# A graph network on one core: contiguous row stores, masks and key counts on ScalarE, a short tail

### What is the reference?

```python
def _genconv(h, edge_attr, src, dst, w1, b1, g1, bb1, w2, b2, t):
    msg = relu(h[src] + edge_attr) + 1e-7
    m = msg * t
    seg_max = segment_max(m, dst)
    ex = exp(m - seg_max[dst])
    alpha = ex / (segment_sum(ex, dst)[dst] + 1e-16)
    out = h + segment_sum(msg * alpha, dst)
    z = relu(layernorm(out @ w1 + b1, g1, bb1))
    return z @ w2 + b2

h = x @ enc_node_w + enc_node_b
e = edge_attr @ enc_edge_w + enc_edge_b
h = _genconv(h, e, ...)                          # layer 0
for i in 1, 2, 3:
    h = h + _genconv(relu(layernorm(h)), e, ...)
y = layernorm(x + relu(layernorm(h)))
```

### What does the change do?

The chunks become 49 of 1024 columns and five of 512, 512, 256, 128 and 128; for these five the numerator of the chunk before runs ahead of the running maximum. The 0/255 mask of a bank and its five bit planes are made by ScalarE (an absolute difference, then five rectifications) and no longer by VectorE; so are the two counts per key row, with a sign function and an accumulated sum. The row table is laid out by block, partition and group of 32 columns, so a chunk is stored by one transfer in which a partition's 32 blocks are one piece of 8 KB; a node's 64 features then stand in two places, and two gathers per node tile fetch them.

```diff
-NCH = -(-COLS // CH)
+NBLK = -(-COLS // CH)
+TAIL = [512, 512, 256, 128, 128]
+WIDTHS = [CH] * ((COLS - sum(TAIL)) // CH) + TAIL
+STARTS = [sum(WIDTHS[:_c]) for _c in range(len(WIDTHS))]
+NCH = len(WIDTHS)
+SLIM = NCH - len(TAIL)
...
-    rows_by_chunk = rows_table[0:BOUNDARY_ROW, :].rearrange("(c b i h) (f e) -> c (h f) i b e", c=NCH, i=SQ, h=HALVES, f=FB)
+    rows_by_block = rows_table[0:BOUNDARY_ROW, :].rearrange("(c p b) e -> c p (b e)", c=NBLK, p=P)
...
+            def store_rows(layer, c):
+                g = layer * NCH + c
+                blk, at = block_of(c)
+                n = (CH - at if layer == 0 and c == NCH - 1 else width(c)) // SQ
+                sp.wait_ge(rows_ready, g + 1)
+                sp.dma_start(rows_by_block[blk, :, at * 2:at * 2 + n * 2 * SQ],
+                             rows[g % 2][:, 0:n].rearrange("i b q j -> i (b q j)")).then_inc(stored[g % 2], 16)
...
-                    for a in range(NSTORE if c < NCH - 1 else NSTORE // 2):
-                        sp.dma_start(rows_by_chunk[c, a, :, 0:n, :],
-                                     rows[g % 2][a * SQ:(a + 1) * SQ, 0:n].rearrange("i b q j -> i b (q j)")).then_inc(stored[g % 2], 16)
...
+                    store_rows(layer, c)
...
-                        pool.indirect_dma_start(out=agg[:, t, :], out_offset=None, in_=rows_table,
-                                                in_offset=bass.IndirectOffsetOnAxis(ap=pos_i[:, t:t + 1], axis=0))\
-                            .then_inc(agg_gathered[i], 16)
+                        for f in range(FB):
+                            pool.indirect_dma_start(out=agg[:, t, f * 2 * SQ:(f + 1) * 2 * SQ], out_offset=None, in_=rows_table,
+                                                    in_offset=bass.IndirectOffsetOnAxis(ap=pos_i[:, f, t:t + 1], axis=0))\
+                                .then_inc(agg_gathered[i], 16)
...
+            def spread_lanes(n, ks):
+                if ks[0] == 0:
+                    act.wait_ge(bits_landed[n % 2], 16 * (n // 2 + 1))
+                    if n > 0:
+                        act.wait_ge(spread, GB * n)
+                    nc.scalar.activation(lane_miss, lane_bytes[n % 2], ACT.Abs, bias=lane_off[:, :]).then_inc(off_lane, 1)
+                    act.wait_ge(off_lane, n + 1)
+                    if n > 0:
+                        act.wait_ge(built, n * PIECES_1H)
+                for k in ks:
+                    nc.scalar.activation(lane_bits[:, k * BW:(k + 1) * BW].bitcast(u8), lane_miss, ACT.Relu,
+                                         bias=bit_value[:, k:k + 1], scale=-float(4 << k)).then_inc(spread, 1)
+
+            def count_keys(i):
...
+                nc.scalar.activation(junk[:, :], key_rows[i % KEY_SLOTS], ACT.Sign, scale=-1.0, bias=query_under[:, i:i + 1],
+                                     accum_out=cnt_eq[:, i:i + 1]).then_inc(counted_under, 1)
+                act.wait_ge(counted_under, i + 1)
+                nc.scalar.activation(junk[:, :], key_rows[i % KEY_SLOTS], ACT.Sign, scale=-1.0, bias=query_over[:, i:i + 1],
+                                     accum_out=cnt_le[:, i:i + 1]).then_inc(keys_counted, 1)
...
                     messages(layer, c)
+                    n = one_hot_bank(layer, c + 3)
+                    building = n is not None and built_in(layer, n)
+                    if building:
+                        spread_lanes(n, range(0, 2))
                     exponents(layer, c)
+                    if building:
+                        spread_lanes(n, range(2, GB))
                     if c < NCH - 1:
                         penalties(layer, c + 1)
+                    if layer == 0 and c in PREP_CHUNKS:
+                        count_keys(c - PREP_CHUNKS[0])
...
             def softmax_sums(layer, c):
-                if c == NCH - 1:
+                if c >= SLIM:
                     numerator_sums(layer, c - 1)
                 running_max(layer, c)
                 if c == NCH - 1:
                     ends_maxima(layer)
-                if 0 < c < NCH - 1:
+                if 0 < c < SLIM:
                     numerator_sums(layer, c - 1)
                 denominator_sums(layer, c)
...
-            def build_masks(n):
-                dve.wait_ge(bits_landed[n % 2], 16 * (n // 2 + 1))
-                d = Steps(build_steps, 2 * n)
-                d.link(v.tensor_scalar(lane_mask.bitcast(u8), lane_bytes[n % 2], node_f[:, 0:1], 255.0, ALU.is_equal, ALU.mult))
-                d.link(v.tensor_tensor(lane_bits.rearrange("p (k c) -> p k c", k=GB),
-                                       lane_mask.bitcast(i32).unsqueeze(1).broadcast_to([P, GB, BW]),
-                                       bit_words[:, :].unsqueeze(2).broadcast_to([P, GB, BW]), ALU.bitwise_and))
-
...
-            def count_keys(i):
-                dve.wait_ge(keys_gathered[i % KEY_SLOTS], 16 * (i // KEY_SLOTS + 1))
-                if i > 0:
-                    dve.wait_ge(keys_counted, i)
-                v.tensor_scalar(junk[:, :], key_rows[i % KEY_SLOTS], query[:, i:i + 1], None, ALU.is_le, ALU.add,
-                                accum_out=cnt_le[:, i:i + 1]).then_inc(counted_le, 1)
-                dve.wait_ge(counted_le, i + 1)
-                v.tensor_scalar(junk[:, :], key_rows[i % KEY_SLOTS], query[:, i:i + 1], None, ALU.is_equal, ALU.add,
-                                accum_out=cnt_eq[:, i:i + 1]).then_inc(keys_counted, 1)
...
-                        build_masks(n)
                         build_part(layer, n, 0)
...
-                        if c in PREP_CHUNKS:
-                            count_keys(c - PREP_CHUNKS[0])
```

More of the change, by code:

```diff
@@ L21 @@
 FB = F // SQ
-NSTORE = P // SQ
 EA = -(-EDGES // HALVES)
@@ L29 @@
 SKIP = (COLS - EA) // P
-BOUNDARY_ROW = NCH * CH * HALVES
-ZERO_ROW = BOUNDARY_ROW + 1
-TABLE_ROWS = BOUNDARY_ROW + 2
+BLOCK_ROWS = P * NSQ
+FB_STEP = SQ * NSQ
+BOUNDARY_ROW = NBLK * BLOCK_ROWS
+ZERO_ROW = BOUNDARY_ROW + FB
+TABLE_ROWS = ZERO_ROW + FB
 EPS_MSG = 1e-7
@@ L60, in width @@
 def width(c):
-    return min(CH, COLS - c * CH)
+    return WIDTHS[c]
 def tiles(c):
@@ L94, in part_of, with block_of @@
     return 0 if i < SPLIT else 1
+def block_of(c):
+    return STARTS[c] // CH, STARTS[c] % CH
 def keep_chunks(b):
@@ L104 @@
     GATHERS_UP_TO.append((GATHERS_UP_TO[_g - SLOTS] if _g >= SLOTS else 0) + HALVES * (gathered_tiles(_g // NCH, _c) - first_tile(_c)))
-assert NCH % SLOTS == 0 and NT % GB == 0 and SUB * P == NB1H * BANK_COLS
+assert sum(WIDTHS) == COLS and NCH % SLOTS == 0 and NCH % 2 == 0 and NT % GB == 0 and SUB * P == NB1H * BANK_COLS
 assert all(tiles(c) == KT and c >= 3 for c in CHOSEN)
@@ L158, in gnn_kernel @@
         scale_of = sb("scale_of", [P, NT])
-        bit_words = sb("bit_words", [P, GB], i32)
-        idx = sb("idx", [P, NCH * KT * HALVES], i32)
+        bit_value = sb("bit_value", [P, GB])
+        lane_off = sb("lane_off", [P, 1])
+        idx = sb("idx", [P, NBLK * KT * HALVES], i32)
         attr = slots("attr", SLOTS, [P, CH])
@@ L199, in gnn_kernel @@
         lane_bits = shared[:, (PIECES_1H + 1) * BW:(PIECES_1H + 1 + GB) * BW].bitcast(i32)
-        lane_mask = shared[:, (PIECES_1H + 1 + GB) * BW:(PIECES_1H + 2 + GB) * BW]
+        lane_miss = shared[:, (PIECES_1H + 1 + GB) * BW:(PIECES_1H + 2 + GB) * BW].bitcast(u8)
         node_in = slots("node_in", 2, [P, TG, F])
@@ L224, in gnn_kernel @@
         junk = sb("junk", [P, RC], u8)
+        query_under, query_over = sb("query_under", [P, NT]), sb("query_over", [P, NT])
         sign = sb("sign", [P, 1])
@@ L242, in gnn_kernel @@
         to_end = sb("to_end", [P, NT])
-        pos_i = sb("pos_i", [P, NT], i32)
+        pos_i = sb("pos_i", [P, FB, NT], i32)
+        pos_n = sb("pos_n", [P, NT], i32)
+        digit_i = sb("digit_i", [P, 3, NT], i32)
+        digit_f = sb("digit_f", [P, 3, NT])
         X = [ctx.enter_context(nc.psum_tensor(f"X{s}", [P, CH], f32)) for s in range(XS)]
@@ L261, in gnn_kernel @@
         banks_landed, bits_steps, bits_ready, bits_stored = sem("banks_landed"), sem("bits_steps"), sem("bits_ready"), sem("bits_stored")
-        bits_landed, build_steps, built = sems("bits_landed", 2), sem("build_steps"), sem("built")
+        bits_landed, off_lane, spread, built = sems("bits_landed", 2), sem("off_lane"), sem("spread"), sem("built")
         used, hot_stored, hot_landed = sem("used"), sems("hot_stored", len(PARTS)), sems("hot_landed", len(PARTS))
@@ L267, in gnn_kernel @@
         rows_found, keys_gathered = sem("rows_found"), sems("keys_gathered", KEY_SLOTS)
-        keys_counted, counted_le, pos_ready = sem("keys_counted"), sem("counted_le"), sem("pos_ready")
+        keys_counted, counted_under, pos_ready = sem("keys_counted"), sem("counted_under"), sem("pos_ready")
         centred, weights_ready = sem("centred"), sem("weights_ready")
@@ L314, in load_attr @@
                 c = g % NCH
-                sp.dma_start(attr[g % SLOTS][:, 0:width(c)], attr_t[c * P:(c + 1) * P, 0:width(c)])\
```

(95 more changed lines are left out.)

2 lines of the change are left out of this document (1 added, 1 removed).

### Where does the old version spend its time?

How to read it: one execution, slowest core, us unless ns; L and a number is a source line. 1 busy time by engine, 2 the same in 40 slices (tenths; PEclk the granted TensorE clock), 3 DMA queues, 4 the chain that set the end, 5 groups by cost and what they waited for, 6 DMA issues and landing times.

```text
span 4540.9 us, 44196 instructions
## 1 busy us (share of the span) xinstructions
PE 2870.6 (63%) x16632; PEld 1384.2 (30%) x16632; DVE 2910.9 (64%) x2828; ACT 1532.7 (34%) x1870; POOL 2531.1 (56%) x2621
## 2 busy tenths in 40 slices
PE   3566666665437777777435777777743677777763
PEld 2223233332313333333222333333331233333322
DVE  6578889788436666666653666666664466666675
ACT  2223333333223333333322333333332233333343
POOL 6565666564365555555345555566526555555542
PEclk6678778787568888788666888888855788888875
DMA  5577777786237777777524777777633577777752
GB/s 155 151 196 203 190 213 217 198 218 164 60 99 196 198 198 198 198 198 197 116 80 113 198 198 198 197 198 199 184 75 101 148 197 198 189 195 194 203 147 45
DMA packets 1038197, 774.19 MB, mean 170 GB/s; under 512 B 912795, under 2 KB 931744, under 8 KB 1014369
## 3 DMA queue, kind: packets, MB, share of 16 engines
q1 hardware_dynamic: 928048, 445.38, 40.4%
q10 hardware_dynamic: 25120, 227.42, 13.7%
q0 software_dynamic: 84816, 98.59, 9.5%
HBM read 478.68 MB, written 292.44 MB: 170 GB/s over the span
## 4 chain that ended last, share of the span: by engine, by line
PE 42%; issue 25%; DVE 12%; another core or an unknown queue 7%; ACT 6%; POOL 4%; DMA 3%; ACTq 0%; SPq 0%; POOLq 0%; DVEq 0%
PE X L522 33%; PE X L505 5%; POOL gath L464 4%; DVE decay L831 2%; PE X L532 2%; DMA one_hot<-one_hot_dram 2%; DVE state_all L846 1%; DVE X L836 1%; DVE state_all L862 1%; ACT X L633 1%; ACT msg L631 1%; DVE rows_all L817 1%; DVE one_hot L932 1%; ACT decay L643 1%
## 5 line engine op out<-in xcount | busy, mean ns | idle before, releaser
L464 POOL DMA_INDIRECT gath<-z_table,idx x2488 | 2411.6, 969 | 1636.0 <-issue 757.5
L522 PE MATMUL X<-one_hot,z_parts 128*64 128x512 fp8e5 x13800 | 2114.5, 424 | 1094.0 <-issue 985.3
L522 PEld LDWEIGHTS X<-one_hot,z_parts 128*64 128x64 bf16 x13800 | 941.9, 120 | 2270.8 <-issue 1687.8
L829 DVE TENSOR_TENSOR decay<-decay,top 128x1 f32<-128x1 f32 x204 | 32.2, 158 | 1389.0 <-ACT X L633 1291.7
L631 ACT ACTIVATE msg<-X,edge_bias 128x1024 f32<-128x1024 f32 (+1 forms) x204 | 225.3, 1104 | 1793.5 <-remote 1105.2
L643 ACT ACTIVATE decay<-X 128x1024 f32<-128x1024 f32 (+1 forms) x204 | 207.1, 1015 | 959.2 <-DVE X L836 642.0
L817 DVE STREAM_TRANSPOSE rows_all<-state_all 128x1024 f32<-128x1024 f32 (+1 forms) x408 | 501.7, 1230 | 7.1
L846 DVE TENSOR_TENSOR_SCAN state_all<-decay,state_all,X 128x1024 f32<-128x1024 f32 (+1 forms) x204 | 466.2, 2285 | 24.5 <-ACT X L648 20.6
L831 DVE TENSOR_TENSOR_SCAN decay<-X,decay 128x1023 f32<-128x1023 f32 (+1 forms) x204 | 474.6, 2327 | 7.3
L862 DVE TENSOR_TENSOR_SCAN state_all<-decay,state_all,X 128x1024 f32<-128x1024 f32 (+1 forms) x204 | 466.0, 2284 | 0.0
L505 PE MATMUL X<-attr,enc_edge 128*128 128x512 f32 x808 | 434.3, 658 | 36.0 <-issue 24.1
(11 more groups left out here) (150 smaller groups left out, 1075.2 us busy)
## 6 DMA issues: line engine op xcount, KB each, us to landing
rows_table<-rows_all SPq DMA_DIRECT2D x802, 256.0 KB
one_hot<-one_hot_dram ACTq DMA_DIRECT2D x69, 1920.0 KB
attr<-attr_t SPq DMA_DIRECT2D x200, 512.0 KB
one_hot<-one_hot_dram ACTq DMA_DIRECT2D x69, 1280.0 KB
one_hot_dram<-one_hot SPq DMA_DIRECT2D x23, 1920.0 KB
gath<-z_table,idx POOLq DMA_INDIRECT x2488
one_hot_dram<-one_hot SPq DMA_DIRECT2D x23, 1280.0 KB
keep<-keep_dram SPq DMA_DIRECT2D x200, 128.0 KB
```

Of the source, the lines that this page charges most:

```text
L464: pool.indirect_dma_start(out=gath[s][:, n * F:(n + 1) * F], out_offset=None, in_=z_table, in_offset=bass.IndirectOffsetOnAxis(ap=idx[:, c ...
L522: last = nc.tensor.matmul(x[h * F:(h + 1) * F, BANK:CH], z_parts[:, i * GB + k, third, :], one_hot[:, i, k, h * BANK:(h + 1) * BANK], star ...
```

### How fast was the old version?

| what | value |
|---|---|
| time of the profiled execution | 4543.04 us |
| span of its trace | 4540.9 us |
| busy: TensorE, VectorE, ScalarE, GpSimd | 63%, 64%, 34%, 56% |
| VectorE busy 700 to 1000 us (layer 0); 1400 to 2000 (layer 1) | 260.5 of 300; 375.3 of 600 |
| ScalarE busy in the same stretches | 109.9 of 300; 220.8 of 600 |
| chain that ended last: TensorE, "issue", VectorE | 42%, 25%, 12% |
| chain that ended last: waits for loads of one-hot banks | 2% |
| row stores: issues, KB each | 802 of 256.0 KB (most) |
| wait for the last row store of layer 0, from 1145.28 us | 6.36 us |
| first source gather of layer 1 | starts at 1223.74 us |

### Faster or slower?

Run time went up by 1.7%.

The kernel after takes 4626.44 us (median of ten runs, 4602.95 to 4650.06) against 4549.54 us before (ten runs): ratio 1.0171, 95% interval 1.0146 to 1.0197. It is slower by some 77 us where 75 us less were forecast.

A forecast was written before the change was run, and what follows sets the result against it. The prediction took VectorE to set the first layer's pace around the one-hot banks, with TensorE waiting for it. It summed 4550 - 70 - 35 + 30 to about 4475 us, range 4390 to 4570.

The forecast's parts named there:

- The second gather costs 8 us a layer: Node stages: the new last gather lands near 1217 us against VectorE's last node group at 1209.2; about 30 us in four layers.
- Layer 0 gives 70 us: First layer: about 105 us of VectorE mask and key-count work moves to ScalarE, saving 70 us.
- Two thirds of the way to the pace of layers 1 to 3: Layer 0's chunks, 21.2 us each, were expected to come about that far towards 18.75 us: 70 us saved.
- The larger store pieces give 35 us: Row stores: 8 KB pieces cut rows from 26% to 12% of DMA time; 35 us of one-hot load waits saved, layers 1 to 3.
- The five short last chunks give nothing net: Chunk tail: added VectorE scans and ScalarE round trips cost as much as a smaller last store gives back.
- The strongest way to slower: Layer 0 and load waits set by TensorE's issue gaps, no relief, 31 us of gathers per layer in full: about 4660 us.
- The chance of slower: Whole kernel: probability 0.14 that the change makes it slower, against 0.80 faster and 0.06 same.

### Why was the prediction wrong?

The main cause, first. The new table keeps a node's 64 features in two places, so GpSimd issues 50 gathers per layer instead of 25, each 1.25 us after the last whatever its size (median 944 ns busy with 512 bytes per partition, 945 ns with 256). The network that uses the rows stands nearly still until the gathers end: TensorE did 46 matmuls in the 30.0 us of the first layer's 25 gathers before, and the same 46 in the 61.4 us of the 50 after. So the added gathering stands in full on the path, four times 31 us, with 2 to 4 us more behind it in each layer. Put alone into the kernel before, the second gather took it from 4533.5 to 4673.8 us (+3.0%); taken alone out of the kernel after, by fetching one piece of 512 bytes (which is not the whole row of that node), it left 4483.0 us, 1.1% faster than before. Together that is +1.9%, and the change measured +1.7%.

From issue to landing a gather took 2.5 us with 512 bytes per partition (median before) and 3.2 us with 256, where the profile gives it: half the bytes were no faster. The page "DMA: Bandwidth & Descriptors" of the Trainium skill (section "Anatomy of one DMA — SWDGE (gpsimd) path") puts about 2.0 us of such a transfer into a fixed part that does not depend on its size; that half the bytes were no faster agrees with it, while the 2.5 and 3.2 us measured lie above its figure.

- **The second gather costs 8 us a layer, 30 us in all: this step failed.** The prediction set the landing of the new last gather (1217 us) against VectorE's last node group (1209.2 us), as though each group went through as soon as its rows were there. But before, VectorE began four of its seven groups only after the gathers had ended at 1182.4 us, and not because it was busy: it worked 7.6 us of the 30.0 that the gathers took. The sum missed by some 110 us here: the runs show 140. The trace before could have told: 41 us from the last gather to the next layer, in each layer, and two waits of 8 us on its chain that nothing in the profile explained, with the fourth group's first step (the reciprocal, L1020) behind them:

```profile
1168.52 8.28 another core or an unknown queue
...
1179.23 8.11 another core or an unknown queue
1190.22 1.75 DVE shared L1020
```

- **Layer 0 gives 70 us: too much, as far as the traces go.** With only masks and key counts moved to ScalarE the kernel ran at 0.990 of the time before, about 46 us less (14 to 78, which does not exclude 70). But from the first source gather to the first fetch of node rows, layer 0 took 1083.5 to 1122.5 us in the six traced kernels with this work on ScalarE, and 1129.3 and 1134.0 us in the two without: 7 to 50 us less. TensorE's wait for VectorE's builds fell, as argued, from 72.5 to 24.3 us in the stretch from 300 to 1000 us, but its "issue" waits grew from 146.2 to 179.7 us. Two thirds of the way to the pace of layers 1 to 3 was a guess that no row bore out, and by that pace (2.45 us less a chunk, 51 chunks) it would have been 83 us and not 70.
- **The larger store pieces give 35 us: about the right size, but not by the wait that was named.** The share of the first queue fell from 40.4% to 27.5%, near the 14 points that the estimate took off. Layers 1 to 3 became 30 us shorter in the traces when 8 KB pieces took the place of 256-byte ones and all else but the fetched rows stayed; the medians show 10 us. The saving was to come out of TensorE's waits for loads of one-hot banks. The traces put only 3.6 us of its waits in these layers down to them with small pieces, and 11.8 us with large ones; what fell, from 704.5 to 637.2 us, was its idle time before one-hot matmuls with no visible cause. How the smaller share comes to help is not shown.
- **The five short last chunks give nothing net: so in the medians, a little in the traces.** With masks on ScalarE, 256-byte pieces and one gather, the kernel took 4495.8 us without them and 4493.4 with them (0.990 and 0.989 of the kernel before). In the traces of the two, layers 1 to 3 took 3078.9 and 3064.0 us to their first node gathers, and 49 and 39.5 us of that, in each layer, from the last source gather on.
- **The strongest way to slower that the prediction named** (the 31 us of gathers in full, nothing of the relief: 4660 us) had the cost that came true, without a reason for it; 4550 and four times 31 make 4674. The measured 4626 us is that with part of the relief back. In the trace of the kernel with 8 KB pieces and one gather, 8 us of this relief came from layer 0 and 49 from layers 1 to 3, the reverse of the forecast's weights. The chance of slower was set too low, since the chain's "another core or an unknown queue" in the node stage was not followed up.

Settled is that the second gather costs this, and that the network follows loads which are not gathers by index: with 50 plain loads of fixed rows issued by SyncE it was done 19.8 us after the last one and the kernel took 4448.5 us; with 50 issued by GpSimd, TensorE did 81 matmuls in the 27.2 us that they took, and the kernel took 4413.0 us. Open is what in the gathers holds TensorE's results back; matmul ends are modelled in the profile, so whether the result or only its signal is late cannot be told.

### What carries over to other kernels?

A layout that makes a store cheaper has a reader: count the reader's transfers, above all gathers by index, whose price here was per issue and not per byte. Before a longer stage is priced by when its last piece lands, look whether its consumer really ran beside it: the time from the last transfer to the consumer's end (41 us here, for a tail of one small group) tells. A wait without a visible releaser that recurs in each layer is part of the price.

### What did the runs show of the hardware that was not expected?

While GpSimd issued gathers by index, ScalarE and VectorE took up TensorE's results 14 to 37 us after the matmuls' ends (near 1132, 1133 and 1139 us, taken up at 1145.95, 1162.79 and 1176.09), having stood idle for 10.0, 14.4 and 28.7 us of that; with plain loads, issued by SyncE or by GpSimd, no wait on TensorE in the first node stage exceeded 3.0 us. It may be the same inside the chunk stages. In the kernel after, with gathers 1.25 us apart from 1508.02 to the last one's end at 1527.73 and again from 1531.68, in order of time:

```profile
1508.88 6.67 PE L541 MATMUL X<-one_hot,z_parts 128*64 128x512 fp8e5 x60
1515.48 1.37 PE L551 MATMUL X<-ident,gath 128*128 128x128 f32 x8
...
1518.70 0.38 PE L541 MATMUL X<-one_hot,z_parts 128*64 128x512 fp8e5 x1 [1.52 <-issue]
1520.13 0.38 PE L541 MATMUL X<-one_hot,z_parts 128*64 128x512 fp8e5 x1 [1.05 <-issue]
...
1529.31 11.69 PE L541 MATMUL X<-one_hot,z_parts 128*64 128x512 fp8e5 x80 [0.81 <-issue]
1531.27 1.11 ACT L651 ACTIVATE msg<-X,edge_bias 128x1024 f32<-128x1024 f32 x1 [12.87 <-remote]
```

ScalarE's L651 needs the transposes L551, done near 1516.9, and starts at 1531.27, 3.5 us after that run of gathers. TensorE's own pace shows no such tie: 60 one-hot matmuls went through in 6.67 us while the gathers ran, others came one at a time with gaps of about 1 us, and the 80 from 1529.31 on went through in 11.69 us although gathers started again. If the late start of L651 is the mechanism of the node stages, it also limits what relief of VectorE can bring in the chunk stages; no run here separates it there.
